# A fused four-layer graph network on one core: second convolution's own rows ahead of its ring copies, a new order in the first two layers, passes joined with index tables a layer ahead

## The edit

- **Semaphores.** The sets have 64 and 77. A pass without work (`Degrees`, `Messages`) stays in its set and clears nothing on the windows way. The pass `roots` is gone: its operations are in `Sage1` (`root` on ACT, `degrees` on DVE, in pieces of half the width for the temporary buffers), after the first 0/1 matrices and before the first `take`. The numbers of the passes follow.
- **Branch.** `both_ways` has the windows way first and the general way behind it, so the windows way falls through the compare and jumps over the general way at its end.
- **Index lists a pass ahead.** Setup loads lists 0 and 1 of the first pass. In each pass SP, at its last block, waits for the last gathers to land and then loads lists 0 and 1 for the next (`lists_ahead`; `Gin` loads both kinds of list for `Update`). POOL's gathers wait only for lists from number 2 on, and `next_index` waits for the list before last.
- **Last store.** The store of the last block and the wait for all stores stand after the two ways have joined (`sync_end`). What a pass waits for inside its loop (the kept bytes in `Sage0` and `Sage1`) thus comes before it.
- **Second convolution.** `skew_late = True` in `Gcn2`: the own rows of block m + 2 are asked for before the ring copies of block m + 3.
- **First layer, PE.** `products(m, 3)` moves from the front of the body to behind `turn(0)` of block m + 1.
- **Second layer, ACT.** For each half q the order is `hidden(2q)`, `hidden(2q + 1)`, `narrow(q)`, `neighbours(2q)`, `neighbours(2q + 1)`.

The diff, cut to its core:

```diff
@@ -78,7 +78,7 @@
-    sets = [[ctx.enter_context(nc.semaphore(f"set{k}_{i}")) for i in range((76, 66)[k])] for k in range(2)]
+    sets = [[ctx.enter_context(nc.semaphore(f"set{k}_{i}")) for i in range((64, 77)[k])] for k in range(2)]
     names, current = {}, [0]
...
@@ -110,6 +110,13 @@
         return sets[1 - current[0]]
+    def same_set():
+        current[0], first[0] = 1, 1
+        names.clear()
+        return sets[1]
...
@@ -285,6 +292,8 @@
+                sp.wait_ge(S("listed"), 1)
+                sp.dma_start(ix_now[:, :], src_ix[:, 0:2 * IX]).then_inc(S("tabs0"), 16)
                 sp.wait_ge(S("pref"), 1)
...
@@ -599,10 +610,10 @@
         way = eng.value_load(flag[0:1, 0:1], min_val=0, max_val=1)
-        with eng.If(way > 0):
+        with eng.If(way < 1):
+            windows()
+        with eng.Else():
             general()
-        with eng.Else():
-            windows()
...
@@ -649,8 +660,8 @@
         def block(m, v, i, c):
-            if v % 4 == 0:
-                pool.wait_ge(S("ix"), landed("ix", c))
+            if v % 4 == 0 and (not isinstance(c, int) or c >= 2):
+                pool.wait_ge(S("ix"), landed("ix", c - 2))
             if not isinstance(m, int) or m >= 2:
...
@@ -856,12 +867,17 @@
         def sync_rows_first(self, sp):
-            self.load_index(sp, 0)
-        def sync_rows_second(self, sp):
-            sp.wait_ge(S("ix"), landed("ix", 0, self.lists))
-            self.load_index(sp, 1)
+            pass
+        next_lists = ((ix_now, src_ix),)
+        def lists_ahead(self, sp):
+            for u in range(2):
+                sp.wait_ge(S(f"rows{u}"), landed(f"rows{u}", (EB + 1 - u) // 2 - 1, ET))
+            for buf, ix in self.next_lists:
+                sp.dma_start(buf[:, :], ix[:, 0:2 * IX]).then_inc(S("next_lists"), 16)
...
@@ -873,7 +889,8 @@
                     sp.sem_inc(S("copying"), 1)
-                sp.wait_ge(S("ix"), landed("ix", c + 1, self.lists))
+                if not isinstance(c, int) or c >= 1:
+                    sp.wait_ge(S("ix"), landed("ix", c - 1, self.lists))
                 self.load_index(sp, c + 2)
...
@@ -889,8 +906,6 @@
-            if windows:
-                self.sync_rows_second(sp)
             start_at_one(sp, self.other)
...
@@ -913,6 +928,8 @@
             def body(m, i, u, v):
+                if windows and self.next_lists and isinstance(m, int) and m == NB - 1:
+                    self.lists_ahead(sp)
                 if windows:
...
@@ -924,10 +941,8 @@
                     self.sync_hot_first(sp, m, i, u)
-                for table, buf, W, signals in self.stores:
-                    for name in signals:
-                        sp.wait_ge(S(name), now(m))
-                    sp.dma_start(block_of(table, m, W), buf[u][:, 0:NT * W]).then_inc(S(f"put{u}"), 16)
+                if exists(m + 1):
+                    self.store(sp, m, u)
                 if windows:
...
@@ -938,6 +953,19 @@
                 body(m, m // 2, m % 2, m)
+            if windows and self.next_lists:
+                sp.wait_ge(S("next_lists"), before(16 * len(self.next_lists)))
+        def store(self, sp, m, u):
+            for table, buf, W, signals in self.stores:
+                for name in signals:
+                    sp.wait_ge(S(name), now(m))
+                sp.dma_start(block_of(table, m, W), buf[u][:, 0:NT * W]).then_inc(S(f"put{u}"), 16)
+        def sync_end(self, sp):
+            self.store(sp, NB - 1, (NB - 1) % 2)
             for u in range(2):
...
@@ -1157,6 +1185,7 @@
                     both_ways(sp, general, lambda: self.sync_loop(sp, True))
+                    self.sync_end(sp)
...
@@ -1433,6 +1462,7 @@
         skew_lead = 3
+        skew_late = True
...
@@ -1507,6 +1537,7 @@
         skew_late = True
+        next_lists = ((ix_now, src_ix), (ix_dst, dst_ix))
...
@@ -1762,10 +1793,14 @@
         def tensor(self, pe, m, i, u, windows):
-            self.products(pe, m, 3)
-            self.front(pe, *later(m, i, u), windows)
-        def front(self, pe, m, i, u, windows):
+            if not exists(m + 1):
+                self.products(pe, m, 3)
+            self.front(pe, *later(m, i, u), windows, m)
+        def front(self, pe, m, i, u, windows, ended=None):
             if not exists(m):
...
@@ -1792,6 +1827,8 @@
             turn(0)
+            if ended is not None:
+                self.products(pe, ended, 3)
             self.inputs_in(pe, i, u)
...
@@ -1858,6 +1896,42 @@
+        def root(self, act):
+            act.wait_ge(S("above"), now(0))
+            nc.scalar.activation(load_b[1][:, 0:z.tiles], load_b[0][:, 0:z.tiles], ACT.Sqrt).then_inc(S("root"), 1)
+        def degrees(self, ve):
+            V = nc.vector
+            T, L = z.tiles, z.tiles // 2
+            above, root = load_b[0][:, 0:T], load_b[1][:, 0:T]
+            parts = [(slice(0, L), sq[0][:, 0:L]), (slice(L, T), sq[1][:, 0:L])]
+            V.tensor_scalar(above, deg[:, :], 1.0, None, ALU.add).then_inc(S("above"), 1)
+            ve.wait_ge(S("root"), now(0))
+            for at, quot in parts:
+                V.reciprocal(quot, root[:, at]).then_inc(S("inverse"), 1)
+            ve.wait_ge(S("inverse"), now(1))
+            for at, quot in parts:
+                V.tensor_tensor(quot, quot, above[:, at], ALU.mult).then_inc(S("quotient"), 1)
+            ve.wait_ge(S("quotient"), now(1))
+            for at, quot in parts:
+                V.tensor_tensor(quot, quot, root[:, at], ALU.add).then_inc(S("twice"), 1)
+            ve.wait_ge(S("twice"), now(1))
+            for at, quot in parts:
+                V.reciprocal(above[:, at], quot).then_inc(S("half"), 1)
+            ve.wait_ge(S("half"), now(1))
+            V.tensor_scalar(dis[:, :], above, 2.0, None, ALU.mult).then_inc(S("dis"), 1)
+            ve.wait_ge(S("dis"), now(0))
+        def vector_loop(self, ve, windows):
+            for m in range(self.ahead - 1):
+                self.hots(ve, m, m, windows)
+            self.degrees(ve)
+            self.take_block(ve, 0, 0, 0, windows)
+            self.hots(ve, self.ahead - 1, (self.ahead - 1) % 2, windows)
+            bodies(ve, lambda m, i, u: self.vector(ve, m, i, u, windows), by=TURN if windows else 2)
         def vector(self, ve, m, i, u, windows):
...
@@ -1881,18 +1955,13 @@
-            hidden(0)
-            hidden(1)
-            neighbours(0)
-            neighbours(1)
-            if windows and exists(m + 1):
-                self.narrow(act, *later(m, i, u), 0)
-            hidden(2)
-            hidden(3)
-            neighbours(2)
-            neighbours(3)
-            if windows and exists(m + 1):
-                self.narrow(act, *later(m, i, u), 1)
+            for q in range(2):
+                hidden(2 * q)
+                hidden(2 * q + 1)
+                if windows and exists(m + 1):
+                    self.narrow(act, *later(m, i, u), q)
+                neighbours(2 * q)
+                neighbours(2 * q + 1)
...
@@ -2106,8 +2174,9 @@
+        next_lists = ()
         def sync_rows_first(self, sp):
-            self.load_index(sp, 0)
             sp.wait_ge(S("zeros"), now(1))
...
@@ -2124,8 +2193,8 @@
                 u = v % 2
-                if v % 4 == 0:
-                    pool.wait_ge(S("ix"), landed("ix", c, 2))
+                if v % 4 == 0 and (not isinstance(c, int) or c >= 2):
+                    pool.wait_ge(S("ix"), landed("ix", c - 2, 2))
                 for h in range(2):
...
@@ -2400,6 +2435,7 @@
                         sp.wait_ge(S("deg"), now(NB - 1))
+                        start_at_one(sp, mine)
...
@@ -2425,16 +2461,15 @@
         setup()
-        Degrees(1, None, General(sums_t, D)).emit()
-        Sage0(2, a["x_rows"], General(sums_t, D, table=a["x_rows"])).emit()
-        roots(3)
-        Sage1(4, n1_t, General(sums2_t, H, table=n1_t)).emit()
-        Sage2(5, n2_t, General(sums_t, D, table=n2_t)).emit()
-        Gcn1(6, y1_t, General(sums_t, D, table=y1_t)).emit()
-        Gcn2(7, y2_t, General(sums_t, D, table=y2_t)).emit()
-        Gin(8, x2_t, General(sums_t, D, table=x2_t)).emit()
-        Messages(9, x3_t, None).emit()
-        Update(10, None, General(sums_t, D, direct=msg_t)).emit()
+        Degrees(2, None, General(sums_t, D)).emit()
+        Sage0(1, a["x_rows"], General(sums_t, D, table=a["x_rows"])).emit()
+        Sage1(2, n1_t, General(sums2_t, H, table=n1_t)).emit()
+        Sage2(3, n2_t, General(sums_t, D, table=n2_t)).emit()
+        Gcn1(4, y1_t, General(sums_t, D, table=y1_t)).emit()
+        Gcn2(5, y2_t, General(sums_t, D, table=y2_t)).emit()
+        Gin(6, x2_t, General(sums_t, D, table=x2_t)).emit()
+        Messages(3, x3_t, None).emit()
+        Update(7, None, General(sums_t, D, direct=msg_t)).emit()
...
...
```

39 lines of the change are left out of this document (6 added, 33 removed).

## The computation

```
L0  three SAGE convolutions:  h = relu(h @ w_self + (segment_sum(h[src], dst) / max(deg, 1)) @ w_neigh + b)
    widths 64 -> 128 -> 128 -> 64
L1  two GCN convolutions, with dis = 1 / sqrt(deg + 1) and a loop at each node:
    out = segment_sum(dis[s] * dis[d] * (x @ W)[s], d) + b,  relu between them
L2  GIN:  h = x + segment_sum(x[src], dst);  x + relu(relu(h @ W1 + b1) @ W2 + b2)
L3  messages mlp([x[src], x[dst], edge_attr]), summed by dst, then mlp([x, sum])
x = layernorm(x + layer(x))    after each
```

## Where the time went without the edit

| what | value |
|---|---|
| median of three runs | 5244.6 us (5239.62 to 5244.79) |
| profiled execution | 5236.44 us, its span 5234.7 us |
| PE busy | 4230.7 us, 81% of the span |
| PEld busy | 3749.4 us, 72% |
| DVE busy | 3327.6 us, 64% |
| POOL busy | 3297.9 us, 63% |
| ACT busy | 2740.8 us, 52% |
| memory read, written | 452.11 MB, 380.15 MB |

### One profiled run, no edit

One profiled execution on the slowest core, in us unless ns is written; L12 is line 12 of the kernel. 1 busy time (PEld: TensorE's weight loads), 2 busy tenths in 40 slices (PEclk: granted clock), 3 DMA queues, 4 the chain that ended last, 5 costly groups with the idle time before them and its releaser, 6 DMA issues. The chain is left out here.

```text
span 5234.7 us, 115742 instructions
## 1 busy us (share of the span) xinstructions
PE 4230.7 (81%) x31393; PEld 3749.4 (72%) x31394; DVE 3327.6 (64%) x6779; ACT 2740.8 (52%) x6900; POOL 3297.9 (63%) x3162
## 2 busy tenths in 40 slices
PE   2899999689999799887999555447888499999997
PEld 1788888588888699887999455445666377666765
DVE  5454454477777488785676577666888355565555
ACT  0455555444444488774444376665666244444444
POOL 1544444187777377756777577747777477777772
PEclk9999999899999899998999777768999799999999
DMA  1677777456666488776787566656777244444442
GB/s 30 204 227 232 235 226 233 156 201 225 221 218 218 172 265 266 250 235 224 271 277 268 156 190 186 192 160 185 220 224 222 74 114 122 114 123 116 115 115 90
DMA packets 442518, 990.98 MB, mean 189 GB/s; under 512 B 157141, under 2 KB 195957, under 8 KB 419960
## 3 DMA queue, kind: packets, MB, share of 16 engines
q1 hardware_dynamic: 341560, 872.37, 49.0%
q0 software_dynamic: 100800, 116.72, 10.8%
HBM read 452.11 MB, written 380.15 MB: 159 GB/s over the span
## 5 line engine op out<-in xcount | busy, mean ns | idle before, releaser
L735 PE MATMUL ps_all<-arena 128*128 x16000 | 2016.7, 285 | 554.0 <-DMA arena<-arena 384.3
L735 PEld LDWEIGHTS ps_all<-arena 128*128 128x128 f32 x16000 | 1983.2, 203 | 624.0 <-issue 623.8
L664 POOL DMA_INDIRECT arena<-n_t,ix_now x784 | 914.8, 1167 | 485.5 <-issue 226.6
L664 POOL DMA_INDIRECT arena<-y_t,ix_now x784 | 804.0, 1025 | 355.7 <-issue 241.0
L664 POOL DMA_INDIRECT arena<-x_rows,ix_now x392 | 375.1, 957 | 441.3 <-PE ps_all L735 303.7
L1097 ACT ACTIVATE arena<-bytes 128x2048 f32<-128x2048 uint8 (+1 forms) x300 | 476.1, 1619 | 307.7 <-DMA bytes<-pairs_d 209.8
L1606 PEld LDWEIGHTS ps_all<-w,tp 128*128 128x128 f32 x4000 | 478.5, 192 | 159.8 <-issue 118.8
L1606 PE MATMUL ps_all<-w,tp 128*128 128x128 f32 x4000 | 496.5, 277 | 71.0 <-ACT store_b L1740 38.9
L664 POOL DMA_INDIRECT arena<-x_t,ix_now x392 | 391.6, 999 | 182.2 <-issue 119.0
L694 DVE TENSOR_TENSOR arena<-iota,window 128x1024 f32<-128x1024 f32 x302 | 363.5, 1220 | 98.2 <-ACT bytes L1062 91.9
L1855 DVE SCALAR_TENSOR_TENSOR tmp<-ps_all,invdeg,load_a 128x128 f32<-128x128 f32 x800 | 225.2, 344 | 211.1 <-PE ps_all L735 188.6
(11 more groups left out here) (202 smaller groups left out, 7861.9 us busy)
## 6 DMA issues: line engine op xcount, KB each, us to landing
x_t<-store_a SPq DMA_DIRECT2D x150, 512.0 KB, 3.2
s_t<-store_a SPq DMA_DIRECT2D x50, 1024.0 KB, 3.9
n_t<-store_b SPq DMA_DIRECT2D x50, 1024.0 KB, 6.2
load_a<-s_t SPq DMA_DIRECT2D x50, 1024.0 KB
bytes<-pairs_d SPq DMA_DIRECT2D x100, 512.0 KB, 6.8
y_t<-store_b SPq DMA_DIRECT2D x100, 512.0 KB
load_b<-x_t SPq DMA_DIRECT2D x100, 512.0 KB
arena<-arena SPq DMA_DIRECT2D x147, 192.0 KB
```

The source lines that it names most:

```text
L664: pool.indirect_dma_start(out=slot_rows(at, W, pitch), out_offset=None, in_=table, in_offset=bass.IndirectOffsetOnAxis(ap=ix_now[:, at:at ...
L735: last = pe.matmul(out(j, 2) if wide else out(j, 1), hot, both(rows) if wide else rows, start=(k == 0), stop=(k == n - 1))
```

## Timing with the edit

Faster: a run takes 1.5% less time than it did.

| | before | with the change |
|---|---|---|
| median | 5243.4 us (4 runs, 5239.62 to 5244.79) | 5163.0 us (4 runs, 5157.31 to 5166.51) |
| profiled span | 5234.7 us | 5155.6 us |

The ratio is 0.9847 (95% interval 0.983 to 0.9864): faster by 80 us, where 104 were forecast (5140, with 5163 inside the range of 5105 to 5187).

A forecast was written before the change was run, and what follows sets the result against it. PE and the order around it bound the first two layers, POOL's line of gathers the later passes. Joins 64.6, first layer 0, second layer 33, second convolution 6.6 sum to 104 off 5244.6: forecast 5140 us, range 5105 to 5187.

The forecast's parts named there:

- First layer's order: PE's transposes of the next block moved ahead of a block's last products: gain 0, bounds 0 to 29 us.
- the ring that was named: First layer: ACT's copy, products, ACT's copy, evacuation (L1731), transposes; its length stays the same, so gain 0.
- Rival A: First layer's order pays as well, 18 us: 5122; chance 10%.
- Second layer's order: ACT's conversion moved behind the first pair of each half block removes PE's 0.66 us wait, x 50: 33 us.
- Rival B: Second layer's order gives nothing, since PE at the end waits for DVE or the gathers: 5173; chance 20%.
- Second convolution: Own rows asked for earlier: 0 in the steady state, 6.6 us at the tail, bounds 0 to 10.
- Rival D: Second convolution slower, copies, sums and DVE in one chain, 16.4 us a block instead of 11.3: 5397; chance 3%.
- Joins: Waits between passes, cut by lists ahead, branch order, stores and hidden roots: 64.6 us, bounds 43 to 71.
- rival C: Joins give only 43 us, the jump at the path's end paid in the open seven times: 5162; chance 13%.
- I take 0.8 to the gather: At each pass's start, 0.8 us from flag to first gather: load, branch and registers, an estimate.
- SP has stored block 48 a whole block (10 us and more) before it needs block 49: At pass ends, the reason to expect SP's jump hidden, except at the second layer.
- a flag load that comes 3 us later after the last store than now: Sign named ahead that the forecast is wrong: the jump at a pass's end lies in the open.

The follow-up runs named there:

- e3: Changed kernel with PE's old order in the first layer (last products before the next block's first transposes): 5166.1 us, ratio to before 0.9851.
- e4: Changed kernel plus, in the first layer, ACT evacuating the next block's first transposes before copying out the last products: 5121.6 us, ratio to before 0.9777.
- e2: Changed kernel with ACT's old order in the second layer (two short copies before the conversion to bytes): 5193.5 us, ratio to before 0.9905.
- e1: Changed kernel with the second convolution's own rows asked for behind the ring copies again: 5164.3 us, ratio to before 0.9855.
- e6: Changed kernel with the general way first in the code again, the windows way jumped to at a pass's start: 5154.4 us, ratio to before 0.9822.
- e9: Changed kernel with lists loaded a block earlier, kept-bytes wait behind the last store, first three loads ahead of the semaphore clears: 5154.4 us, ratio to before 0.9848.
- e7: Changed kernel with each pass's two first index lists loaded at that pass's start again, in one DMA: 5168.6 us, ratio to before 0.9859.
- e11: Changed kernel with both the branch order and the index lists' place undone: 5181.0 us, ratio to before 0.9891.
- e12: The unchanged kernel before, profiled a second time: gather lines of second convolution and Update 547.4 and 1038.8 us.
- e10: Kernel of e4 with the general way first again and the first three loads ahead of the clears: 5117.3 us, ratio to before 0.9767.

## Looking back

### Why the prediction was right, and where it was off

**First layer's order: right, and the reason shown.** 0 forecast, 0.1 measured; e3 puts the order back at no cost, e4 cuts the ring that was named and gains 33 us in that pass. Rival A falls: the order didn't pay.

**Second layer's order: right in place and size.** 33 forecast, 33.9 in the change's trace and 30.9 in e2. Rival B falls. POOL is the next bound there, as the upper end of this term had it.

**Second convolution: right at the tail.** 6.6 forecast; the last take comes 23.7 us behind the last gather in place of 29.9, and e1 gives 5.8. That the wait for `own_t` would go to "near nothing" was wrong. Rival D falls: a block is 470 / (333 / 8) = 11.3 us, as before.

**Joins: right in kind, 15 us too large.** 64.6 and the tail's 6.6 make 71; the table gives 56. Without the tail's 6 the joins give 50, between the forecast's 64.6 and rival C's 43. Three steps failed.
- "I take 0.8 to the gather": it is 1.4 to 1.5 in each of seven passes, 5 us in all. I had the flag load's length and guessed the rest.
- The start: "0.8 for eleven more semaphores". The first load is issued 1.3 us later, and its issue lasts 1.87 us in place of 0.39, so the first data come 2.8 us late:

```profile
6.90 1.87 SPq L268 DMA_DIRECT2D arena<-src_pt  x1
```

- "SP has stored block 48 a whole block (10 us and more) before it needs block 49": in the drain blocks follow faster than in the loop. At the end of the first convolution list load, landing and jump hold SP from 2844.76 to 2851.24 (rows in e6). DVE had the rows of the two stores ready at 2847.1 and 2849.5:

```profile
2845.81 1.28 DVE L1413 TENSOR_TENSOR store_b<-ps_all,deg 128x512 f32<-128x512 f32 x2
...
2848.21 1.28 DVE L1421 TENSOR_TENSOR store_a<-store_a,sq 128x512 f32<-128x512 f32 x2
```

The last store is 2.2 us late, and the flag 2.8 (40.9 us behind the last gather in place of 38.1). With the lists a block earlier (e9) the last store follows DVE at once, so the jump alone is covered up to there.

Rival C's mechanism is at work in more places than this one. In the second layer's tail the last store is issued 2.8 us behind ACT's last operation (before the change at once), where the prediction took nothing. In the third layer's tail the last store does follow DVE at once, but the flag comes 5.0 us behind it (2292.90 to 2297.86) in place of 3.0 (2361.94 to 2364.98):

```profile
2292.90 0.34 SPq L963 DMA_DIRECT2D y_t<-store_b  x1
```

Two instruction packets run beside this store, at 2293.59 and 2293.62, and the store's own packets end 4.0 us behind its issue in place of 2.3. In all nine profiles with the windows way first the flag is 4.0 to 5.0 us behind this store, with instruction packets beside it; in all five profiles with the general way first it is 3.0 us, with none. From DVE's last operation to the flag, the changed kernel loses against e6 2.3, 1.5, 1.9, 3.0, 0.2 and 0.0 us in the six tails, 8.9 in all, where C had 21 and the forecast 3, at the first layer. Of the signs named ahead, "a flag load that comes 3 us later after the last store than now" thus came in part.

The rest of the 15 is some 5 us in the joins behind the second layer (the late store above), the second convolution and Gin. The third layer's join looks right, 4.6 where 5.1 were forecast, but by luck: the drain ahead of its last store was 2.0 us shorter than before. Of Gin's, 2.7 us lie between its last gather and DVE's last operation, and over the kernels with lists ahead that join is 57.8 to 64.2 us, so it is within the spread.

**The rule on fetches.** "Runtime: NRT & Kernel Launch" of the Trainium skill says in "Instruction fetch mechanics" that a taken branch to a target outside the two pages held has to fetch that page first. SP's jump of 2.6 us (e7, e11), with instruction packets in that time, agrees, and so do the packets beside the late stores in the tails. POOL's 0.1 to 0.4 us in e6 say nothing against it: at the second convolution's start (flag at 2859.36, gather at 2860.93) no instruction packet has ended before POOL issues its gather, so POOL waited for none there.

**Reordering the branch won nothing here.** I credited each join with the wait before its first gather, and did not ask which of two edits removes it. e6, e7 and e11 are the square of it. Flag to first gather, mean of seven passes, is 6.2 us with neither edit, 3.6 with the branch order alone, 1.7 with the lists alone and 1.5 with both. By the ratios the new order of the ways wins 17 us without the lists ahead (the intervals just overlap; 19.7 in the spans of the traces) and costs 13 with them, which isn't shown: those intervals overlap, and the spans differ by 1.9 the other way.

**The other 11 us** are in the lines of gathers, 22 us shorter in sum where 33 were forecast: 3.5 won in the third layer and 6.8, 4.1 and 4.4 lost in the last three. e1 and e12 take the first of these from the change. What remains for Gin and Update stays open: Gin's line is 517.0 to 527.6 us over all kernels, with the changed kernel's 523.2 inside. (The prediction's 917 us of work in 900 us of Update show that 0.33 us a gather is a little too much there; no term hangs on it.)

### What to carry to other kernels

When two edits attack the same wait at a join, price them as a square (neither, each, both): here the two together were worth 4.7 us a pass, the one alone 4.5, the other alone 2.6, and the second on top of the first 0.2. A hole in the bounding engine is only worth filling if what the engine needs next doesn't hang on the same ring; look one instruction further, and move the partner engine's instruction with it. Slack of a queue at a pass's end is to be read from the drain, not from the loop's period. A jump taken off the start of a pass can still slow the last store at its end: look for instruction packets beside it.

### What the runs showed of the hardware

A jump far over code costs by engine and by place: at the starts of e6 and e11 SP's first load comes 0.3 to 3.8 us later than without the jump, PE's branch lasts 0.2 to 4.9 us, and POOL's gather in e6 comes 0.1 to 0.4 us later. At the first convolution's start of e11 instruction packets run until 0.1 us before SP's delayed load. A store of 512 KB with such packets beside it has its last packet ended 3.1 to 4.1 us behind its issue in place of 2.3 (third layer's tail, nine profiles against five).

An instruction that issues a DMA lasts 1.1 to 2.2 us in some places in place of 0.4 to 0.6: the first load at 6.90 (1.8 to 2.1 us) in every changed kernel with the clears ahead of it, the list load at 2845.18 in every profile with the windows way first and that load in the last block (1.2 us; 0.56 in e6 and e10, which have the general way first). An instruction packet stands in or beside both, but many ring copies take over 1 us to issue with none near; why is open.

The same pass of 392 gathers took 542.7 to 551.5 us from one profiled kernel to the next. In the change's trace 5.6 of the 6.9 us above the first profile of before lie within the gathers themselves, of which 108 last over 1 us in place of 0.94, against 100. The count alone does not decide it: e12 has 100 too and took 547.4 us.
